# Moving the step between two attention blocks into the tile pipeline of the second

### Which function is being tuned?

```python
h = _layernorm(x, axis=-1) * (1 + ca) + sa
x = x + ga * attention(h, Wq, bq, Wk, bk, Wv, bv, Wo, bo)   # softmax, 16 heads
h = _layernorm(x, axis=-1) * (1 + cb) + sb
x = x + gb * local_transformer(h, ...)                      # 2 layers
```

### Which lines change?

The finish phase is taken out. For the first three batches, the denominators are loaded back during the next batch's full attention, one copy per head as 128x128 instead of one for each of 128 rows; they are inverted there (ScalarE and GpSimd), stored, loaded again with each head's row spread over 8 partitions, and multiplied into the numerators on GpSimd, which lie in `xa`. For the last batch the same is done at the start of the transformer phase. The projection by `wo`, the residual and the layer norm become steps of the slots of the first layer, at offsets ahead of the tiles that need them (`early`). All engines' slot loops are put in another order, and the steps of the feed-forward part use the shared PSUM banks in another assignment. The bias of the attention's output is added to `x_t` on GpSimd during the full attention. The transfers of the transformer's weights, which were all started in the first group, are started seven at a time in the groups of the first batch. The new orders on ScalarE and VectorE are left out below, as are further waits for the shared banks.

```diff
+def load_heads(sp, t, b):
+    for c in range(2):
+        sp.wait_ge(t["out_placed"][c], OUT_INC * NG * (b + 1) + 1)
+    after(sp, t["inverse_saved"], 16 * b)
+    rows = t["head_rows"].rearrange("j (h k d) n -> k (j h) d n", h=GH, k=4)
+    sp.dma_start(t["den"][:, :], rows[1, :, 0, b * N:(b + 1) * N].rearrange("g (a n) -> g a n", n=P)
+                 ).then_inc(t["den_loaded"], 16)
+    sp.dma_start(t["xa"][:, b, 1:N + 1], rows[0, :, :, b * N:(b + 1) * N]).then_inc(t["heads_loaded"], 16)
+def save_inverse(sp, t, b):
+    sp.wait_ge(t["inverse_ready"], b + 1)
+    sp.dma_start(t["inverse_rows"][b].rearrange("h (a n) -> (h a) n", n=P), t["inverse"][:, :]
+                 ).then_inc(t["inverse_saved"], 16)
+def spread_inverse(sp, t, b):
+    sp.wait_ge(t["inverse_saved"], 16 * b + 16)
+    after(sp, t["context_ready"], b)
+    src = t["inverse_rows"][b].rearrange("h (a n) -> h a n", a=1).broadcast_to((H, HD, N))
+    sp.dma_start(t["inverse_all"][:, :], src).then_inc(t["inverse_loaded"], 16)
+def guess_inverse(nc, act, t, b):
+    act.wait_ge(t["den_loaded"], 16 * b + 16)
+    after(act, t["inverse_saved"], 16 * b)
+    nc.scalar.activation(t["inverse"][:, :], t["den"][:, :], ACT.Ln).then_inc(t["den_logged"], 1)
+    act.wait_ge(t["den_logged"], b + 1)
+    nc.scalar.activation(t["inverse"][:, :], t["inverse"][:, :], ACT.Exp, scale=-1.0).then_inc(t["den_guessed"], 1)
+def refine_inverse(nc, pool, t, b):
+    pool.wait_ge(t["den_guessed"], b + 1)
+    den, inverse = t["den"][:, :], t["inverse"][:, :]
+    nc.gpsimd.tensor_tensor(den, den, inverse, ALU.mult).then_inc(t["den_step"], 1)
+    pool.wait_ge(t["den_step"], 2 * b + 1)
+    nc.gpsimd.tensor_scalar(den, den, -1.0, 2.0, ALU.mult, ALU.add).then_inc(t["den_step"], 1)
+    pool.wait_ge(t["den_step"], 2 * b + 2)
+    nc.gpsimd.tensor_tensor(inverse, inverse, den, ALU.mult).then_inc(t["inverse_ready"], 1)
+def divide_context(nc, pool, t, b):
+    pool.wait_ge(t["heads_loaded"], 16 * b + 16)
+    pool.wait_ge(t["inverse_loaded"], 16 * b + 16)
+    heads = t["xa"][:, b, 1:N + 1]
+    nc.gpsimd.tensor_tensor(heads, heads, t["inverse_all"][:, :], ALU.mult).then_inc(t["context_ready"], 1)
...
+                    if b and j == 1:
+                        save_inverse(sp, t, b - 1)
                     if not final:
                         place_rows(g + 1, (j + 1) % NG, 0)
-                    if first and j == 0:
-                        for dst, src in LOADS:
+                    if b and j == 0:
+                        load_heads(sp, t, b - 1)
+                    if b and j == 1:
+                        spread_inverse(sp, t, b - 1)
+                    if first:
+                        for dst, src in LOADS[7 * j:7 * j + 7]:
...
+            def add_bias(b):
+                x = t["x_t"][:, b * N:(b + 1) * N]
+                nc.gpsimd.tensor_scalar(x, x, t["ga_bias"][:, b:b + 1], None, ALU.add)
...
+                        refine_inverse(nc, pool, t, b - 1)
+                    if b and j == 2:
+                        divide_context(nc, pool, t, b - 1)
+                    if j == 3:
+                        add_bias(b)
...
+                        if b and (j, n) == (1, 2):
+                            guess_inverse(nc, act, t, b - 1)
...
-def finish_attention_phase(nc, t, dram):
...
+        in_sq, in_rstd = t["xb"][:, 3, 1:CH + 1], t["xb"][:, 3, CH + 1:N + 1]
...
-        ps_o, ps_v = ps_t0, ps_t1
+        ps_o, ps_v = ps_t1, ps_t1
+        ps_attn, ps_in, ps_in_var = ps_a[:, :], ps_b[:, :], ps_t0
         ps_out, ps_cen, ps_var, ps_down = ps_b[:, :], ps_b[:, :], ps_a[:, :], ps_a[:, :]
-        ps_gate, ps_linear = (ps_b[:, :], ps_t1, ps_a[:, :]), (ps_a[:, :], ps_a[:, :], ps_b[:, :])
+        ps_gate, ps_linear = (ps_a[:, :], ps_b[:, :], ps_b[:, :]), (ps_b[:, :], ps_a[:, :], ps_a[:, :])
...
+            load_heads(sp, t, B - 1)
+            save_inverse(sp, t, B - 1)
             for s in SLOTS:
-                if tile(s, -2) is not None:
-                    mix_values(tile(s, -2))
-                if chunk(s, -6) is not None:
-                    shift(chunk(s, -6))
+                if chunk(s, 13) is not None:
+                    shift(chunk(s, 13))
+                if tile(s, 15) is not None:
+                    mix_values(tile(s, 15))
+                if s == 13:
+                    spread_inverse(sp, t, B - 1)
...
+            def project_attention(c):
+                pe.wait_ge(t["context_ready"], c // 2 + 1)
...
+                nc.tensor.matmul(ps_attn, t["wo"][:, :], t["xa"][:, c // 2, 1 + (c % 2) * CH:1 + (c % 2 + 1) * CH],
+                                 start=True, stop=True).then_inc(attn_projected, 1)
+            def centre_in(c):
+                pe.wait_ge(x_updated, c + 1)
+                after(pe, hidden_ready[0], c - 3)
...
+                nc.tensor.matmul(ps_in, t["center"][:, :], t["x_t"][:, c * CH:(c + 1) * CH], start=True, stop=True
+                                 ).then_inc(in_centred, 1)
+            def variance_in(c):
+                pe.wait_ge(in_squared, c + 1)
+                after(pe, probs_kept, TPC * c - 7)
...
+                nc.tensor.matmul(ps_in_var, t["mean"][:, :], in_sq[:, :], start=True, stop=True
+                                 ).then_inc(in_var_ready, 1)
...
             for s in SLOTS:
-                if tile(s, 0) is not None:
-                    project_v(tile(s, 0))
-                if tile(s, 2) is not None:
-                    similarity(tile(s, 2))
-                if tile(s, 3) is not None:
-                    turn_probs(tile(s, 3))
-                if tile(s, 0) is not None:
-                    project_qk(tile(s, 0))
-                if chunk(s, 10) is not None:
-                    linear1(chunk(s, 10))
-                if chunk(s, 8) is not None:
-                    centre(chunk(s, 8))
-                if tile(s, 4) is not None:
-                    turn_heads(tile(s, 4))
-                if chunk(s, 9) is not None:
-                    gate1(chunk(s, 9))
                 if tile(s, 3) is not None:
                     weigh_values(tile(s, 3))
-                if chunk(s, 10) is not None:
-                    linear2(chunk(s, 10))
-                if chunk(s, 9) is not None:
-                    gate0(chunk(s, 9))
                 if chunk(s, 11) is not None:
                     project_down(chunk(s, 11))
                 if tile(s, 1) is not None:
                     turn_qk(tile(s, 1))
-                if chunk(s, 7) is not None:
-                    project_out(chunk(s, 7))
                 if chunk(s, 8) is not None:
                     variance(chunk(s, 8))
                 if chunk(s, 9) is not None:
                     gate2(chunk(s, 9))
                 if chunk(s, 10) is not None:
-                    linear0(chunk(s, 10))
+                    linear2(chunk(s, 10))
+                if early(s, -7) is not None:
+                    project_attention(early(s, -7))
+                if chunk(s, 7) is not None:
+                    project_out(chunk(s, 7))
+                if early(s, -6) is not None:
+                    centre_in(early(s, -6))
+                if tile(s, -1) is not None:
+                    project_v(tile(s, -1))
+                if tile(s, 1) is not None:
+                    similarity(tile(s, 1))
+                if tile(s, 2) is not None:
+                    turn_probs(tile(s, 2))
+                if tile(s, -1) is not None:
+                    project_qk(tile(s, -1))
+                if early(s, -6) is not None:
+                    variance_in(early(s, -6))
+                if chunk(s, 9) is not None:
+                    linear1(chunk(s, 9))
+                    linear0(chunk(s, 9))
+                if tile(s, 3) is not None:
+                    turn_heads(tile(s, 3))
+                if chunk(s, 8) is not None:
+                    gate0(chunk(s, 8))
+                    gate1(chunk(s, 8))
+                if chunk(s, 7) is not None:
+                    centre(chunk(s, 7))
...
+            def square_in(c):
+                act.wait_ge(in_centred, c + 1)
+                after(act, in_var_ready, c)
+                nc.scalar.activation(in_sq[:, :], ps_in, ACT.Square).then_inc(in_squared, 1)
+            def root_in(c):
+                act.wait_ge(in_var_ready, c + 1)
+                after(act, in_scaled, c)
+                nc.scalar.activation(in_rstd[:, :], ps_in_var, ACT.Ln, bias=t["eps_col"][:, :]).then_inc(in_logged, 1)
+                act.wait_ge(in_logged, c + 1)
+                nc.scalar.activation(in_rstd[:, :], in_rstd[:, :], ACT.Exp, scale=-0.5).then_inc(in_rstd_ready, 1)
...
+            def add_attention(c):
+                b, x = c // 2, t["x_t"][:, c * CH:(c + 1) * CH]
+                dve.wait_ge(attn_projected, c + 1)
+                nc.vector.scalar_tensor_tensor(out=x, in0=ps_attn, scalar=t["mod"][:, 2, b:b + 1], in1=x,
+                                               op0=ALU.mult, op1=ALU.add).then_inc(x_updated, 1)
```

(188 more changed lines are left out.)

58 lines of the change are left out of this document (38 added, 20 removed).

### What did one profiled run look like?

The page is one execution under the profiler, slowest core; times in us unless marked ns, Lnnn a source line. Parts: engine busy times, 40 slices in busy tenths (PEclk is TensorE's granted clock), DMA queues, the critical chain, the costliest instruction groups (busy, mean ns, idle before and its releaser), DMA issues. The chain is left out here.

```text
span 1566.3 us, 28815 instructions
## 1 busy us (share of the span) xinstructions
PE 1417.1 (90%) x10974; PEld 600.2 (38%) x10974; DVE 1204.5 (77%) x1442; ACT 1130.2 (72%) x1973; POOL 548.2 (35%) x476
## 2 busy tenths in 40 slices
PE   6699899999999999998557899999999999999986
PEld 3212122222222222221124555555555555555552
DVE  3599799999999999991546677777777777777763
ACT  3528788888888888888534576777766676777753
POOL 3300030000000000000226667666666667666630
PEclk9859999999999999999778999999999999999998
DMA  3933211111111110000411111111111111011001
GB/s 96 262 119 109 65 32 38 33 37 34 35 35 35 34 36 24 15 15 14 114 27 35 29 34 27 31 35 30 34 32 32 35 29 35 22 35 35 22 8 54
DMA packets 50321, 70.78 MB, mean 45 GB/s; under 512 B 10339, under 2 KB 21773, under 8 KB 50061
## 3 DMA queue, kind: packets, MB, share of 16 engines
q1 hardware_dynamic: 50189, 68.98, 16.7%
HBM read 24.26 MB, written 23.07 MB: 30 GB/s over the span
## 5 line engine op out<-in xcount | busy, mean ns | idle before, releaser
L613 DVE TENSOR_REDUCE row_max<-ps_max 128x1 f32<-128x1024 f32 x512 | 603.3, 1220 | 32.4 <-PE ps_max L648 28.1
L585 ACT ACTIVATE probs<-ps_score 128x512 f32<-128x512 f32 x1024 | 529.0, 603 | 84.5 <-PE ps_score L675 84.2
L648 PE MATMUL ps_max<-k_stack,q_stack 48*128 48x512 bf16 x1024 | 352.6, 400 | 11.8 <-PEq L86 7.3
L675 PE MATMUL ps_score<-q_stack,k_stack 51*128 51x512 bf16 x1024 | 311.0, 386 | 30.9 <-ACT probs L585 24.1
L689 PE MATMUL ps_out<-probs,v_slots 128*16 128x512 f32 x2048 | 273.5, 601 | 0.0
L1630 POOL TENSOR_TENSOR turned<-unit,table 128x1024 f32<-128x1024 f32 x64 | 151.0, 2359 | 256.2 <-DVE unit L1495 256.2
L675 PEld LDWEIGHTS ps_score<-q_stack,k_stack 51*128 51x128 bf16 x1024 | 76.5, 94 | 356.4 <-ACT probs L585 315.7
L509 POOL TENSOR_TENSOR max_parts<-zeros,row_max 128x16 bf16<-128x16 f32 x32 | 7.3, 229 | 576.4 <-DVE row_max L613 576.4
L1634 POOL TENSOR_TENSOR turn_sin<-unit,table 128x512 f32<-128x512 f32 x128 | 160.2, 1273 | 0.0
L1638 POOL TENSOR_TENSOR turned<-turned,turn_sin 128x1024 f32<-128x1024 f32 x64 | 151.2, 2362 | 5.0
L1505 DVE TENSOR_REDUCE top<-ps_sim 128x8 f32<-128x1024 f32 x64 | 78.2, 1223 | 71.4 <-PE ps_sim L1144 71.4
(11 more groups left out here) (168 smaller groups left out, 2067.7 us busy)
## 6 DMA issues: line engine op xcount, KB each, us to landing
v_mix<-v_aug SPq DMA_DIRECT2D x128, 130.0 KB, 2.3
part_rows<-qk_parts SPq DMA_DIRECT2D x48, 256.0 KB, 6.2
head_rows<-head_out SPq DMA_DIRECT2D x32, 256.0 KB, 2.1
q_stack<-part_rows SPq DMA_DIRECT2D x32, 192.0 KB, 3.8
k_stack<-part_rows SPq DMA_DIRECT2D x32, 192.0 KB, 4.7
x_tok<-in_L_attn_x_dram SPq DMA_DIRECT2D x8, 256.0 KB, 3.2
q_stack<-max_rows SPq DMA_DIRECT2D x128, 3.0 KB
numer<-head_rows SPq DMA_DIRECT2D x4, 512.0 KB, 4.8
```

What stands on the lines that cost most here:

```text
L585: nc.scalar.activation(probs[:, n % RING, h], ps_score[slot % BANKS][:, :], ACT.Exp, scale=ATT_SCALE).then_inc(bank_read, 1)
L613: nc.vector.tensor_reduce(row_max[:, c, q, h:h + 1], ps_max[k % 2][:, :, :].rearrange("p a k -> p (a k)"), AX.X, ALU.max).then_inc(max_tak ...
L648: mm = nc.tensor.matmul(ps_max[k % 2][:, half, :], t["q_stack"][rows, 2 * j + pair, q * P:(q + 1) * P], t["k_stack"][rows, 2 * j + pair, h ...
L675: nc.tensor.matmul(ps_score[slot % BANKS][:, :], t["k_stack"][rows, 2 * j + pair, k * P:(k + 1) * P], t["q_stack"][rows, 2 * j + pair, c * ...
```

### How long did it take before?

| | us |
|---|---|
| time, median of 3 runs (1564.99 to 1571.76) | 1565.94 |
| the profiled execution: its time, its span | 1568.05, 1566.3 |
| busy in the span: PE, DVE, ACT, POOL | 1417.1 (90%), 1204.5 (77%), 1130.2 (72%), 548.2 (35%) |
| mean granted clock of TensorE, share of full speed | 0.963 |

### What did the forecast say?

The prediction took TensorE to bound the local transformer and VectorE the full attention. It summed 1565.9 - 37 (boundary) + 15 (work in the slots) = 1544 us, with a range of 1528 to 1559.

### Did it help?

The kernel now needs 2.9% less time.

The changed kernel takes 1522.67 us (median of 4 runs, 1520.69 to 1526.66) against 1567.9 us for the kernel before on the same chip: 45.2 us less, a ratio of 0.9707 with a 95% interval from 0.9683 to 0.9731. The forecast was 1544 us with a range of 1528 to 1559.

What follows compares the result with a forecast made beforehand.

Steps and rivals of the forecast that it cites:

- The boundary: Between attention and transformer: tile 0 no longer waits for all eight chunks, only two; 37 us earlier.
- The shift of 2.45 us: Before tile 0: a shift counted in the path to tile 0, beside two projection, centring and variance rounds and elementwise steps.
- The forecast of about 762 us for tile 0: Start of the transformer's first tile, estimated from profile rows: about 762 us instead of 799.17, 37 us earlier.
- The weight loads were not what it waited for: In the full attention, held by VectorE: the transformer's weight loads did not delay it, so it should hardly move.
- The other half of the sentence: In the full attention: the inversions that enter it lie mostly on engines other than VectorE, so it should hardly move.
- The work put into the slots: First-layer slots: six chunks with three matmul pairs of 1.12 us, 20 us of TensorE, counted as 15 us for early room.
- The new order ... I count nothing for it: Slot loops of the transformer: reordering can win at most the 2% in which TensorE idles; counted as nothing.
- The way to the other side: Feed-forward and new steps share two banks, TensorE waits: 4 us per chunk, 64 us, about 1608 us; slower 0.07.

### Why was the prediction right about the boundary and wrong about the size?

The main cause of the 45.2 us is that the finish phase is no longer waited for between the attention and the first tile of the transformer. With the dealt weight loads and the new order of the slots, but the finish phase kept, the kernel took 1555.27 us; dissolving the phase brought it to 1522.67, 32.6 us. That has two parts. With the denominators inverted during the attention and only projection, residual and norm left in a phase of its own it took 1537.12 us, so the early inversion is worth 18.2 us, and moving six of the eight chunks into the slots 14.5 us: some 25 us off the boundary, less 10.8 us that their work costs in the slots. The remainder is 8.2 us for the weight loads and 4.5 us for the new order.

- **The boundary, forecast at 37 us: right.** The prediction counted two rounds of three matmul pairs at half clock ahead of tile 0, with the elementwise steps between them. From the last copy of the attention's output to tile 0's first matmul it was 56.3 us and is 18.5, so 37.8 us less. The shift of 2.45 us that the forecast adds was not waited for: it was started at 749.50 us, and TensorE was in the second round until tile 0. The forecast of about 762 us for tile 0 itself missed mainly because the attention ended 6.6 us earlier: it started at 754.81.
- **"The weight loads were not what it waited for": wrong.** This term was put at nothing and is 8.2 us. No row was read for it. Starting the 23 loads took SyncE's queue from 142.96 to 161.1 us; the refills of the buffers that hold the attention's operands, and the transfers of the row maxima, which the scores need, stood behind them, so the maxima started 4.2 us late and landed among the refills. TensorE waited 6.5 us for those maxima, once. With the loads dealt over four groups, and nothing else of the change but the tables made from them one batch later, the kernel took 1559.79 us against 1567.98, and that wait is gone. An average over the attention hides it: VectorE was 93% busy there (531.63 of 570 us), but one wait of 6.3 us for that stall is a fifth of its 32.4 us of idle time ahead of the 512 reductions. The other half of the sentence held: the inversions hardly moved the attention, which took 585.28 us from the second copy of its output to the last with the loads dealt alone and 585.60 in the changed kernel.
- **The work put into the slots, forecast to cost 15 us: right in kind, too large.** The prediction counted 18 matmul pairs at 1.12 us, the duration of one, made 20 us of it, and took off 5 for room in the first slots. But durations overlap: pairs that follow each other start 0.86 us apart at full clock, so the 18 pairs hold TensorE for 15.5 us. The kernel that keeps projection, residual and norm in a phase of their own takes 258.03 us from tile 0 to tile 24, by when all eight chunks are done, and the changed kernel 268.83, so the work cost 10.8 us. Two chunks in the first eight tiles cost 2.3 us (86.00 against 83.70), and four in the full slots 8.5, 2.1 us a chunk. That TensorE limits the full slots is shown by issuing these matmuls twice, which made the kernel 12.9 us slower: in the full slots the second copies hold TensorE for 10.3 us and cost 10.3, while in the first eight tiles 5.2 us of them cost only 1.7.
- **Faster first tiles, a term that the sum does not have: 5.0 us.** Already with the early inversion, and no work moved into the slots, the first eight tiles took 83.70 us, against 88.65 with the whole finish phase; this is part of the 18.2 us. The granted clock was 1.00 in the ten microseconds from 50 us after tile 0's rotation, where the kernel with the whole finish phase was still at 0.83. Why the clock rose sooner was not tried and stays open.
- **"The new order ... I count nothing for it": wrong by 4.5 us.** The bound, the 2% in which TensorE idles, held: four tiles went from 43.9 to 43.6 us, 3.1 us over the 64 tiles. But the order also sets how fast the pipeline empties behind the last tile, 67.5 us before and 65.6 with it, and that was not counted.
- **The way to the other side, two shared banks that stall TensorE at each chunk: it did not happen.** From 900 to 1000 us, where every four slots hold input steps, TensorE is busy 98.74 of 100 us, against 98.02 before.

So the steps that failed are two terms put at nothing, loads and order (12.7 us), and the size of the work in the slots (15 us for 10.8); the first tiles' 5.0 us had no term. With the 0.8 us by which the boundary gave more, these are 22.7 us, against the 21.3 us by which the forecast of 1544 us missed, within the spread of the runs.

### What carries over to other kernels?

Before a phase between two pipelines is called overhead, split what it holds: what can be done while the pipeline ahead runs (here the inversion, 18.2 us), what must precede only the first tile, and what can follow in the slots (14.5 us). Price a burst of transfers by the time that its starts take on the issuing queue and by what stands behind them in that queue, not by bytes alone. Where the pipeline's limiting engine still has a ramp, put added work there first: issuing the input steps' matmuls twice cost a third of the added TensorE time in the first eight tiles (1.7 of 5.2 us) and all of it in the full slots (10.3 of 10.3 us). Count matmuls that follow each other by the distance of their starts (0.86 us a pair here) and not by the duration of one (1.02 us).

### What did the runs show of the hardware that was not expected?

**Starting transfers is a cost of its own.** The 23 weight loads took SyncE 18.1 us to start (142.96 to 161.1), and the maxima behind them started 4.2 us after they were ready. Dealt over four groups, the same starts took 14.2 us in all, the maxima started 0.03 us after they were ready, and the kernel took 8.2 us less; how much of this is the late start and how much the transfer engines being busy was not tried apart. The starts of small loads stretched most: two loads of 1 KB took 4.27 us to start in the burst, and the same two 0.99 us when dealt. The Trainium skill's page "DMA: Bandwidth & Descriptors", section "Issuing engines are not separate DMA queues", says that the time on the sequencer to initiate a DMA is usually small relative to the DMA itself. No run here sets one start against its own transfer; what cost time here was the sum of many starts in a queue that also carries transfers on the path.

**A tiny VectorE operation can last as long as GpSimd's.** The clipping of the norms, 128x16, takes 0.18 us where GpSimd is idle, and 2.27 us beside the division of a batch by GpSimd. Timeline of the changed kernel:

```profile
761.09 0.18 DVE L1466 TENSOR_SCALAR clipped<-norms 128x16 f32<-128x16 f32 x1
...
780.78 2.35 POOL L136 TENSOR_TENSOR xa<-xa,xb 128x1024 f32<-128x1024 f32 x1
...
780.90 2.27 DVE L1466 TENSOR_SCALAR clipped<-norms 128x16 f32<-128x16 f32 x1
```

It started 0.12 us after GpSimd's operation and ended with it, at 783.17 against 783.13. The Trainium skill's page "SBUF — State Buffer", section "Who interferes with whom", says that the two engines share a pair of ports which one holds for a whole instruction while the other is fully blocked, and that `tensor_scalar` can be among the instructions concerned. The trace agrees. GpSimd's rotation does it too (the clipping at 769.74 took 1.30 us and ended with it), and in the kernel before the longest clipping took 1.41 us.

**The clock of the first tiles differs between kernels with the same slots.** With the same slot loops the first eight tiles took 88.65 us behind the whole finish phase and 83.70 us behind the one without the inversions, with the granted clock at 1.00 from 30 us after tile 0 in the latter and still changing between its two levels (1.2 and 2.4 GHz) at 50 us in the former. It is not the chance of one execution: the mean granted clock, though over the whole span, was 0.962 in all four runs of the former and 0.969 to 0.973 in those of the latter. What sets it off was not tried, so 5.0 of the 18.2 us of the early inversion have this as their reading, not as a shown cause.
